# A message-passing layer: node steps three iterations behind the edge steps, and the share product moved within the iteration

**Profile.** One profiled execution on the slowest core, in us unless ns is written; L12 is line 12 of the kernel. 1 busy time (PEld: TensorE's weight loads), 2 busy tenths in 40 slices (PEclk: granted clock), 3 DMA queues, 4 the chain that ended last, 5 costly groups with the idle time before them and its releaser, 6 DMA issues.

```text
span 1115.7 us, 28133 instructions
## 1 busy us (share of the span) xinstructions
PE 1053.7 (94%) x6534; PEld 804.3 (72%) x6534; DVE 942.0 (84%) x3012; ACT 870.7 (78%) x2059; POOL 798.8 (72%) x794
## 2 busy tenths in 40 slices
PE   3689999999999999999999999999999999999971
PEld 2367777777777777777777777777777777777751
DVE  6568888988988988988888888888888889888872
ACT  0268888888888888888888888888888888887862
POOL 7777777777777777777777777777777777777200
PEclk9999999999999999999999999999999999999995
DMA  7268989999998999989999998999998999999760
GB/s 187 76 175 259 255 254 257 277 264 253 266 270 250 273 253 267 269 250 270 265 254 267 261 256 268 260 262 267 264 256 267 254 259 275 255 259 275 219 164 32
DMA packets 276571, 272.30 MB, mean 244 GB/s; under 512 B 35324, under 2 KB 201364, under 8 KB 276540
## 3 DMA queue, kind: packets, MB, share of 16 engines
q1 hardware_dynamic: 197594, 194.23, 61.5%
q0 software_dynamic: 25088, 51.43, 16.6%
q10 hardware_dynamic: 53858, 26.29, 8.3%
HBM read 194.34 MB, written 77.48 MB: 244 GB/s over the span
## 4 chain that ended last, share of the span: by engine, by line
PE 86%; DVE 4%; DMA 2%; ACT 2%; POOL 2%; issue 1%; SPq 1%; ACTq 0%; DVEq 0%; POOLq 0%
PE pZn L651 14%; PE pHn L639 14%; PE pHn L636 14%; PE pM L617 7%; PE pAU L626 7%; PE pXdH L611 7%; PE pXdH L613 7%; PE pXn L605 7%; PE pXs L596 4%; PE pXdH L596 4%; POOL xd L407 1%; DMA agw<-agu_d 1%; POOL xs L407 1%; DMA agu_d<-agu 1%; ACT on L764 1%
## 5 line engine op out<-in xcount | busy, mean ns | idle before, releaser
L407 POOL DMA_INDIRECT xs<-in_x_dram,gi x392 | 400.9, 1023 | 120.9 <-issue 119.1
L407 POOL DMA_INDIRECT xd<-in_x_dram,gi x392 | 393.9, 1005 | 119.5 <-issue 119.2
L764 ACT ACTIVATE on<-on,offset,rstd 128x128 f32<-128x128 f32 x784 | 322.7, 491 | 5.5 <-DVE offset L1059 5.4
L639 PEld LDWEIGHTS pHn<-lm,agw 128*128 128x128 f32 x1536 | 201.5, 191 | 93.0 <-issue 90.8
L651 PE MATMUL pZn<-u,hn 128*128 128x128 f32 x1568 | 208.3, 276 | 0.4 <-ACT hn L754 0.3
L639 PE MATMUL pHn<-lm,agw 128*128 128x128 f32 x1536 | 202.6, 275 | 0.6 <-DVE lm L1022 0.6
L636 PE MATMUL pHn<-xnT,u1a 128*128 128x512 f32 x384 | 196.6, 594 | 0.0
L651 PEld LDWEIGHTS pZn<-u,hn 128*128 128x128 f32 x1568 | 191.8, 193 | 1.1 <-ACT hn L754 1.1
L1041 DVE TENSOR_TENSOR on<-pZn,on 128x512 f32<-128x512 f32 x196 | 134.7, 687 | 54.6 <-PE pZn L651 51.0
L1045 DVE BATCH_NORM_STATS2 stats<-on 128x6 f32<-128x128 f32 x784 | 171.0, 281 | 6.7
L730 ACT ACTIVATE h<-h,b1c 128x512 f32<-128x512 f32 x98 | 70.8, 722 | 99.9 <-DVE h L1000 99.9
(11 more groups left out here) (105 smaller groups left out, 1179.4 us busy)
## 6 DMA issues: line engine op xcount, KB each, us to landing
agw<-agu_d SPq DMA_DIRECT2D x784, 64.5 KB
xn<-in_x_dram SPq DMA_DIRECT2D x98, 512.0 KB, 5.9
out_dram<-on SPq DMA_DIRECT2D x97, 512.0 KB
agu_d<-agu ACTq DMA_DIRECT2D x98, 258.0 KB
wb<-ws_d SPq DMA_DIRECT2D x98, 256.0 KB
mk<-mask_d SPq DMA_DIRECT2D x98, 128.0 KB
xs<-in_x_dram,gi POOLq DMA_INDIRECT x392
xd<-in_x_dram,gi POOLq DMA_INDIRECT x392
```

The costliest lines, as they stand in the source:

```text
L407: pool.indirect_dma_start(rows[:, u, j, :], None, x[:, :], bass.IndirectOffsetOnAxis(ap=gi[:, u, k, j:j + 1], axis=0)).then_inc(done, 16)
L639: last = nc.tensor.matmul(bk[:, :].rearrange("p (g j q) -> p j g q", j=G, q=P // G)[:, j], agw[:, u, b * G + j, 0:D], lm[:, b * G + j, :]. ...
L764: last = nc.scalar.activation(z, z, ACT.Identity, bias=offset[:, b, g:g + 1], scale=rstd[:, b, g:g + 1])
```

**Timings so far.**

| | before |
|---|---|
| median of 3 runs | 1115.15 us (1114.87 to 1115.16) |
| profiled execution: time, span | 1117.31 us, 1115.7 us |
| TensorE (PE) busy | 1053.7 us, 94% |
| VectorE (DVE) busy | 942.0 us, 84% |
| ScalarE (ACT) busy | 870.7 us, 78% |
| GpSimd (POOL) busy | 798.8 us, 72% |
| moved | 272.30 MB, 244 GB/s |

**Task.**

```python
msg_in = jnp.concatenate([h[src], h[dst], w[:, None]], axis=1)
msg = jax.nn.relu(msg_in @ W1 + b1) @ W2 + b2
agg = jax.ops.segment_max(msg, dst, num_segments=n)
deg = jax.ops.segment_sum(jnp.ones((dst.shape[0],), jnp.int32), dst, num_segments=n)
agg = jnp.where((deg > 0)[:, None], agg, jnp.zeros((), h.dtype))
upd_in = jnp.concatenate([h, agg], axis=1)
return jax.nn.relu(upd_in @ U1 + c1) @ U2 + c2
# then: x = layernorm(x + that, axis=-1), eps 1e-5
```

**Change tried.** DELAY goes from 4 to 3. `edge_share` and `share_rows`, which ran for the previous edge step early in the next iteration, run for the iteration's own edge step: on TensorE after the second `node_hidden`, on ScalarE after the second `node_relu`. Iterations with edges only get an order of their own, in which the next step's transposes come before the messages. At the end the windows of the last two node steps are loaded one after the other in the first nodes-only iteration.

```diff
--- before.py
+++ after.py
@@ -21,7 +21,7 @@
     J = NB // P
     assert -(-N // NB) == STEPS
     R = 4
-    DELAY = 4
+    DELAY = 3
     CH = -(-E // (P * P))
     EP = CH * P * P
     ROWS = STEPS * EB
@@ -249,6 +249,10 @@
         def hidden_bank(i, u, b):
             return pM if b == 1 and lone(i, u) else pHn
 
+        def edges_only(i, u):
+
+            return isinstance(i, int) and R * i + u < DELAY
+
         HEAD = 2
         LOOP_END = (STEPS - R) // R
         TAIL = STEPS + DELAY - R * LOOP_END
@@ -372,10 +376,14 @@
 
             def iteration(i, u):
                 nxt, ahead, done = at(i, u, 1 - DELAY), at(i, u, 2 - DELAY), at(i, u, -DELAY - 1)
+                if isinstance(i, int) and R * i + u > STEPS:
+                    nxt = ahead
                 if real(*nxt):
                     if isinstance(i, int) and R * i + u == DELAY - 1:
                         sp.wait_ge(win_ok, 1)
                     window_loads(*nxt)
+                if isinstance(i, int) and R * i + u == STEPS:
+                    window_loads(*ahead)
                 if real(*ahead) and (not isinstance(i, int) or R * ahead[0] + ahead[1] > 1):
                     node_load(*ahead)
                 if real(*at(i, u, 2)):
@@ -656,8 +664,6 @@
                 node, node_next = at(i, u, -DELAY), at(i, u, 1 - DELAY)
                 edge_next, edge_past = at(i, u, 1), at(i, u, -1)
                 if real(*node) and lone(*node):
-                    if real(*edge_past):
-                        edge_share(*edge_past)
                     transpose_nodes(*node, 1)
                     node_hidden(*node, 0)
                     node_hidden(*node, 1)
@@ -666,6 +672,15 @@
                     node_updates(*node, 0)
                     node_updates(*node, 1)
                     return
+                if edges_only(i, u):
+                    message_hidden(i, u)
+                    pe.wait_ge(h0_ok, R * i + u + 1)
+                    transpose_edges(*edge_next)
+                    messages(i, u)
+                    edge_share(i, u)
+                    if real(*node_next):
+                        transpose_nodes(*node_next, 0)
+                    return
                 if real(i, u):
                     message_hidden(i, u)
                 if real(*node):
@@ -673,11 +688,11 @@
                     node_hidden(*node, 0)
                 if real(i, u):
                     messages(i, u)
-                if real(*edge_past):
-                    edge_share(*edge_past)
                 if real(*node):
                     node_updates(*node, 0)
                     node_hidden(*node, 1)
+                if real(i, u):
+                    edge_share(i, u)
                 if real(*edge_next):
                     transpose_edges(*edge_next)
                 if real(*node_next):
@@ -770,8 +785,6 @@
                 edge_next, edge_past = at(i, u, 1), at(i, u, -1)
                 if real(*node) and lone(*node):
                     node_rows_T(*node, 1)
-                    if real(*edge_past):
-                        share_rows(*edge_past)
                     node_relu(*node, 0)
                     root(*node_past, 1)
                     if lone(*node_past):
@@ -791,16 +804,19 @@
                     node_relu(*node, 0)
                 if real(*node_past):
                     normalise(*node_past, 1)
-                if real(*edge_past):
-                    if isinstance(i, int) and R * i + u == 1:
-                        act.wait_ge(tables_ok, 3)
-                    share_rows(*edge_past)
+                if edges_only(i, u):
+                    edge_rows_T(*edge_next)
                 if real(i, u):
                     biased_max(i, u)
                 if real(*node):
                     node_relu(*node, 1)
+                if real(i, u):
+                    if isinstance(i, int) and R * i + u == 0:
+                        act.wait_ge(tables_ok, 3)
+                    share_rows(i, u)
+                if real(*node):
                     root(*node, 0)
-                if real(*edge_next):
+                if real(*edge_next) and not edges_only(i, u):
                     edge_rows_T(*edge_next)
                 if real(*node_next):
                     node_rows_T(*node_next, 0)
```

**Predicted.** The prediction took TensorE to bound the long middle, busy 909.87 of 910 us, at about 10.5 us per iteration. Its sum was 1115 - 9 (ends) + 29 (relu) + 8 (late windows) = 1143 us, range 1106 to 1175.

**Effect.** New time over old: 1.0771, so slower.

The changed kernel takes 1201.72 us (1196.88 to 1208.25) where the kernel before takes 1115.16: the ratio is 1.0771, with a 95% interval of 1.073 to 1.0813. It is slower by 87 us. The profiled execution took 1196.88 us, with a span of 1195.3 us.

The account below looks back on a forecast made before the run.

Parts of the forecast that it names:

- late windows: Share product moves later, its store starts 2.6 us later, and queue and VectorE already wait in some iterations: +8 us.
- the uncovered relu: Before the first node update, ScalarE's relu loses the share product's cover: 0.3 us x 95 = +29 us.
- A gain of 4 us: In the first and last stretches, the new order may hide some 4 us more of TensorE's idle time.
- the relu's wait doesn't heal: Residual, edge sum and edge relu hang on the update before, so the 0.3 us wait is paid nearly every iteration.
- The ends: One edges-only and one nodes-only iteration fewer save roughly 3 and 2 us, the new order some 4: about -9 us.
- The way to the other side: Relu is done before TensorE needs it, windows arrive in time, only the ends count: 1106 us; faster was given 0.18.

**Why the prediction was right about the direction and wrong about the size.**

The kernel before took 1115 us; the forecast was 1143 us with a range of 1106 to 1175; the changed kernel took 1201.72. Slower was right, and both mechanisms that were named are real. Their sizes were not right: 8 us were put on late windows, which cost 43, and 29 us on the uncovered relu, where the new order costs 47 to 49. A gain of 4 us that the new order was to bring in the first and last iterations came out as a loss.

**The main cause.** The change lost 0.84 us in each iteration (10.54 to 11.38 us between message products), from two causes of about equal weight. First, the loop from the share product over its table in DRAM to the windows no longer fits: with the windows kept from waiting on the newest edge step (its rows left out of the result where they were needed), the changed kernel took 1158.57 us and 11.01 us per iteration, so this loop costs 43 us. Second, the share product no longer covers ScalarE's relu before the first node update: with four iterations of distance and the new order the kernel took 1166.0 us, 49 us more than the kernel before beside it (1117.23), and some transposes put into the gap (with the store's issue moved behind the edge copies) brought it to 1121.58. In steps, each at three iterations of distance and starting from the 1117.23 us of the kernel before: the old order with windows that wait for nothing new took 1111.53 us (-6), the new order with such windows 1158.57 (+47), the changed kernel itself 1201.72 (+43).

**The windows: the term that failed.** The forecast put 8 us on them, and they cost 43. It had the right rows: before the change, the load queue waited for the stored rows in 28 iterations and VectorE for windows in 21, so the slack was already used up in a quarter to a third of the 86 iterations of that stretch. It also had the delay, 2.6 us later for the share product. It then guessed a price instead of following the loop. The chain of waits of the changed kernel has the loop (start us, us, what; L351 reads window positions, L354 issues window loads, L1035 and L1038 make the one-hot operands, L1057 adds the residual):

```profile
503.70 5.98 DMA agu_d<-agu
...
509.86 0.30 SPq L351
...
511.40 0.35 SPq L354
...
512.98 1.93 DMA agw<-agu_d
...
515.12 0.24 DVE near L1035
515.39 0.70 DVE lm L1038
...
516.29 0.70 DVE on L1057
```

From the issue of the store at 503.70 to VectorE's first use of the windows at 515.12 it is 11.4 us. From there the loop goes on to the next store but one, so it closes once in two iterations. Over 78 middle iterations, in the median: in the kernel before VectorE came to the windows 12.2 us after the issue of the store that they wait for. In the new order with windows that wait for nothing new it would come to them 9.9 us after that issue, and in the changed kernel it got them after 11.3 us. So the old order left some 0.9 us to spare (12.2 - 11.3, an estimate), and the new one asked for the windows 2.3 us sooner after the store. VectorE's program has the residual (517.0 at its end) and the edge sum behind the one-hot operands, so these, the relu and the next products come later too. Where this loop is made to close once per iteration, by the shorter distance alone with the old order, the kernel takes 1769.04 us, 17.4 us per iteration.

The landing is the largest piece of the loop shown, with 5.98 us. The store stands on the chain of the changed kernel 24 times between 100 and 1000 us, with a median landing of 5.5 us, but a store is on the chain when it lands late. Of all stores whose landing the trace holds in full, the median is 3.9 us (67 stores, 2.7 to 7.1), and in the kernel before it was 4.0 (75 stores, 2.8 to 4.8): the typical landing didn't change, the place of the store did. In the kernel of 1769 us, where the DMA engines were idle much more (154 GB/s instead of 228), the median is 2.5 us. The Trainium skill, "DMA: Bandwidth & Descriptors", section "Anatomy of one DMA — SWDGE (gpsimd) path", gives a fixed cost of about 2.0 us plus the bytes divided by 436e3 (in us), for transfers issued from GpSimd; for these 258 KB, issued from ScalarE, an estimate by that page is 2.6 us. The quiet case agrees with it at 2.5 us; in the two busy kernels the measured 3.9 and 4.0 us decide.

**The relu: right mechanism, too small.** The forecast was 0.3 us per iteration and 29 us in all; the new order costs 0.49 us per iteration (11.03 against 10.54) at four iterations of distance. Of that, 0.40 us is the uncovered relu: with the store's issue moved out of the way of the edge copies an iteration still took 10.94 us, and filling the gap brought it to 10.53. The forecast read a wait of 0.25 us off the timeline and counted little for the weights. The products behind the exposed weight load also take longer: the first update takes 0.99 us up to the next product group (503.65 to 504.64 in that kernel) where it took 0.89. The Trainium skill, "TensorE: Matmul & The Clock Gate", section "Step-by-step: what each phase is for", says that TensorE pulls weight loads ahead of running products. The traces agree where the weights exist early, with a load 0.11 us ahead of its product; here the weights are the relu's output, and load and product start together.

**The copy that was left out.** The other 0.09 us were in no term. In the new order ScalarE's wait and issue for the store stand ahead of the copies of the transposed edge rows, which the next edge step's hidden product needs. At that place TensorE lost 0.26 us per iteration (the second update and the hidden product's first half took 1.05 and 0.96 us up to the next product, against 0.89 and 0.86). Moving the issue behind the copies took all of this away but gave back only 7.7 us (1166.0 to 1158.26), 0.09 us per iteration, because most of the stall lay beside the loop through the relu and hid in it: the wait ahead of the first update grew instead, from 1.02 to 1.20 us after the messages in the mean.

**That the relu's wait doesn't heal: right.** The chain before that relu hangs on the node update before it, and an iteration can't be shorter than this chain plus the products that follow. Of two stalls in one iteration, removing the one outside this loop gained little, and 0.43 us of products moved from behind the relu to under it paid 0.41 us per iteration.

**The ends: right in kind, and lost again.** About -9 us was forecast, 5 of them for the two iterations fewer and 4 that the new order might hide. With the old order, three iterations of distance and windows in time (the newest rows left out again) the kernel took 1111.53 us, so the shorter ends are worth 6 us. The other 4 came out with the opposite sign: with windows in time and three iterations of distance in both, the fifth message product starts at 77.4 us in the new order and at 73.4 in the old. In the changed kernel the tail is only 2 us shorter: the windows of the last two node steps are loaded as one run of 16, and TensorE waits behind them for the node rows that the same queue loads next.

```profile
1144.19 13.39 SPq L354 DMA_DIRECT2D agw<-agu_d  x16
...
1161.83 1.11 PE L613 MATMUL pXn<-ident,xn 128*128 128x128 f32 x4 [7.17 <-DMA xn<-in_x_dram]
```

The run of 16 starts 11.8 us after the last message product, as its windows wait for the last stored rows. With windows that don't, the same run starts 4.8 us after it and the tail is 56.8 us instead of 62.9, so some 6 of the 43 us of late windows lie here.

**The way to the other side** was that the engines settle into a phase in which the relu and the windows come in time, 1106 us. Neither came in time. The middle returned to 10.53 and 10.54 us only in kernels in which the relu was covered again and the windows had slack by other edits.

**What to carry to other kernels.**

When a software pipeline is shortened by one stage, write down every loop that now closes within one iteration fewer, with the store's landing, the load queue's issue time and the in-order engine's place in it, and compare the sum with the iteration; a slack that is already used up in some iterations says that little is left for a later store (here 0.9 us, against a store that came 2.3 us later). Before a product is moved out from between two dependent steps, ask what it was covering, and put another product that is ready into the gap: 0.43 us of transposes were worth 37 us here. Of two stalls in one iteration, first remove the one on the loop that sets the iteration; the other may hide in it. A landing time taken from the chain of waits is that of the late ones; take it from all transfers too.

**What the runs showed of the hardware that was not expected.**

The same store of 258 KB landed 2.5 us after its issue, in the median, in a kernel that moved 154 GB/s, and 3.9 and 4.0 us after it in kernels that moved 228 and 244 GB/s; single stores took up to 7.1 us. So a landing time taken from a quiet kernel is too short for a loop in a busy one. What sets the difference beside the load was not tested.

In the kernel that took 1769 us (the old order with three iterations of distance) the granted TensorE clock fell to 0.50 of full speed, that is 1.2 GHz, in a part of each loop that followed waits (columns: stretch in us, its length, busy us and count of PE, PEld, DVE, ACT and POOL, granted clock, DMA share, GB/s):

```profile
503.50:505.60 2.10, 2.08 (x3) 1.05 (x4) 1.74 (x5) 2.10 (x6) 1.79 (x2) 0.50 0.91 184
...
508.00:514.00 6.00, 6.00 (x39) 4.80 (x39) 1.94 (x9) 3.35 (x8) 0.00 (x0) 0.95 0.26 68
```

Ahead of the first stretch TensorE had stood still for 2.62 us, waiting for the edge relu. A message product took 2.08 us there, and 1.02 us at full clock; the mean granted clock of that kernel was 0.825, and 0.985 in the changed one. Part of its 17.4 us per iteration is therefore this slower clock in the loop itself.
